# The two score passes of a fused attention kernel: 96 and 98 contraction rows in place of 128, and no clearing of the rows that fall away

## The edit

Both passes take slices of the stacks: the max pass rows 0 to 95, the score pass rows 0 to 97. The four transfers of zeros at the end of each `load_stack`, the tile they read, and the memsets of rows 96 to 127 are gone; the ones in the key stack are written as 32-bit words that hold two bf16 ones. The semaphore counts follow.

```diff
+TWO_ONES = float(np.array([0x3F803F80], np.uint32).view(np.float32)[0])
-PRESETS = 3 + 3 * GROUPS + 2 + 2
+PRESETS = 2 + GROUPS + 2 + 2
-        no_max = sb("no_max", [2, S], BF16)
...
-                for i in range(GH):
-                    sp.dma_start(stack[0][g][STACK:STACK + 2, i, :], no_max[:, :]).then_inc(stack_loaded[g], 16)
...
-                nc.tensor.matmul(scores[step % RING][:, 0:w], stack[1][g][:, i, P * kb:P * (kb + 1)],
-                                 stack[0][g][:, i, q0:q0 + w], start=True, stop=True).then_inc(scores_ready, 1)
+                nc.tensor.matmul(scores[step % RING][:, 0:w], stack[1][g][0:STACK + 2, i, P * kb:P * (kb + 1)],
+                                 stack[0][g][0:STACK + 2, i, q0:q0 + w], start=True, stop=True)\
+                    .then_inc(scores_ready, 1)
...
-                    pe.wait_ge(stack_loaded[g], 16 * 16 * (b + 1))
+                    pe.wait_ge(stack_loaded[g], 16 * 12 * (b + 1))
...
-                    last = nc.tensor.matmul(bank[:, i, :], stack[0][g][:, h0 + i, P * qb:P * (qb + 1)],
-                                            stack[1][g][:, h0 + i, k0:k0 + kw],
+                    last = nc.tensor.matmul(bank[:, i, :], stack[0][g][0:STACK, h0 + i, P * qb:P * (qb + 1)],
+                                            stack[1][g][0:STACK, h0 + i, k0:k0 + kw],
...
-            nc.vector.memset(no_max[:, :], 0.0).then_inc(presets_ready, 1)
-            for z in range(2):
-                for g in range(GROUPS):
-                    nc.vector.memset(stack[z][g][STACK:P, :, :], 0.0).then_inc(presets_ready, 1)
-            dve.wait_ge(presets_ready, PRESETS - GROUPS)
             for g in range(GROUPS):
-                nc.vector.memset(stack[1][g][STACK:STACK + 2, :, :], 1.0).then_inc(presets_ready, 1)
+                nc.vector.memset(stack[1][g][STACK:STACK + 2, :, :].bitcast(F32), TWO_ONES).then_inc(presets_ready, 1)
```

## The computation

```python
q = _rope(split_heads(x @ Wq.T), pos); k = _rope(split_heads(x @ Wk.T), pos); v = split_heads(x @ Wv.T)
score = jnp.einsum('bqd,bkd->bqk', q, k)              # head size 16, 1024 x 1024
score = jnp.where(causal[None], score, -jnp.inf)
attn = jax.nn.softmax(score / jnp.sqrt(jnp.float32(D_K)), axis=-1)
out = jnp.einsum('bqk,bkd->bqd', attn, v)
...
x = x + _L0_attn_ref(_layernorm(x, axis=-1), L0_attn_Wq, L0_attn_Wk, L0_attn_Wv, L0_attn_Wo)
x = x + _L0_ffn_ref(_layernorm(x, axis=-1), L0_ffn_rhs)
```

## The kernel as it stood

| What | Value |
|---|---|
| Median of 3 runs (lowest, highest) | 1544.14 us (1538.02, 1544.98) |
| The profiled execution's own time | 1541.68 us |
| Its span in the profile | 1539.2 us |
| Mean granted TensorE clock | 0.953 of full speed |
| Busy: TensorE matmul, weight load | 1243.8 us (81%), 544.5 us (35%) |
| Busy: VectorE, ScalarE, GpSimd | 997.8 us (65%), 894.1 us (58%), 795.2 us (52%) |
| Mean DMA traffic | 92 GB/s |

### Profiler output for the unedited kernel

How to read it: one execution, slowest core, us unless ns; L and a number is a source line. 1 busy time by engine, 2 the same in 40 slices (tenths; PEclk the granted TensorE clock), 3 DMA queues, 4 the chain that set the end, 5 groups by cost and what they waited for, 6 DMA issues and landing times.

```text
span 1539.2 us, 30193 instructions
## 1 busy us (share of the span) xinstructions
PE 1243.8 (81%) x7925; PEld 544.5 (35%) x8064; DVE 997.8 (65%) x1960; ACT 894.1 (58%) x1985; POOL 795.2 (52%) x822
## 2 busy tenths in 40 slices
PE   4369998898888888888887988888888988989754
PEld 2123333343433334343333433333343433434212
DVE  6477665767666766767666676576757686677604
ACT  2107665757556675666656575575755666666743
POOL 3682828374561928447291654718375381921212
PEclk9789999999999999999999999999999999999986
DMA  3356273634527164551735346271554527261121
GB/s 129 86 111 94 66 114 94 120 78 79 115 82 140 46 105 103 100 115 51 123 102 103 90 74 120 79 136 52 93 108 96 110 60 130 74 130 16 38 56 50
DMA packets 108310, 141.28 MB, mean 92 GB/s; under 512 B 18160, under 2 KB 70640, under 8 KB 108144
## 3 DMA queue, kind: packets, MB, share of 16 engines
q1 hardware_dynamic: 105072, 138.73, 43.1%
q10 hardware_dynamic: 3072, 0.53, 0.2%
HBM read 78.38 MB, written 34.60 MB: 73 GB/s over the span
## 4 chain that ended last, share of the span: by engine, by line
PE 48%; issue 11%; DVE 11%; ACT 9%; SPq 7%; DMA 6%; POOL 5%; ACTq 2%; DVEq 0%; POOLq 0%
PE o_bank L561 12%; PE scores L544 11%; PE max_bank L579 9%; PE side_bank L598 6%; DVE maxima L834 4%; ACT probs L708 4%; SPq L388 4%; PE side_bank L613 4%; PE side_bank L603 3%; DMA stack_q<-no_max 3%; PE max_bank L576 3%; ACT xn L772 2%; POOL parts L1107 2%; DVE ff_out L948 1%; DVE res L896 1%
## 5 line engine op out<-in xcount | busy, mean ns | idle before, releaser
L834 DVE TENSOR_REDUCE maxima<-max_bank 128x1 f32<-128x512 f32 (+4 forms) x1248 | 759.7, 644 | 455.7 <-PE max_bank L579 398.0
L708 ACT ACTIVATE probs<-scores 128x512 f32<-128x512 f32 (+3 forms) x1536 | 672.9, 492 | 433.5 <-PE scores L544 356.5
L544 PE MATMUL scores<-stack_q,stack_k 128*128 128x512 bf16 (+3 forms) x1460 | 476.7, 332 | 79.7 <-ACT probs L708 58.3
L1132 POOL TENSOR_SCALAR_AFFINE_SELECT probs<-probs 128x512 f32<-128x512 f32 x256 | 165.8, 648 | 555.2 <-ACT probs L708 554.3
L579 PE MATMUL max_bank<-stack_k,stack_q 128*128 128x512 bf16 (+3 forms) x1473 | 437.7, 334 | 8.1 <-DVE maxima L834 5.0
L561 PE MATMUL o_bank<-probs,v_unit 128*32 128x512 f32 (+3 forms) x3072 | 333.3, 507 | 15.8 <-POOL probs L1132 8.3
L544 PEld LDWEIGHTS scores<-stack_q,stack_k 128*128 128x128 bf16 x1536 | 149.5, 99 | 387.5 <-ACT probs L708 254.6
L576 PE MATMUL max_bank<-mask,ident_b 128*128 128x128 bf16 (+2 forms) x736 | 182.8, 248 | 59.7 <-DMA stack_q<-no_max 29.6
L579 PEld LDWEIGHTS max_bank<-stack_k,stack_q 128*128 128x128 bf16 x1536 | 151.6, 100 | 107.9 <-DVE maxima L834 28.7
L576 PEld LDWEIGHTS max_bank<-mask,ident_b 128*128 128x128 bf16 x736 | 72.9, 99 | 143.2 <-DVE maxima L834 75.8
L561 PEld LDWEIGHTS o_bank<-probs,v_unit 128*32 128x32 f32 x3072 | 61.5, 109 | 132.7 <-issue 76.6
(11 more groups left out here) (78 smaller groups left out, 1084.8 us busy)
## 6 DMA issues: line engine op xcount, KB each, us to landing
stack_q<-q_scratch SPq DMA_DIRECT2D x192, 128.0 KB
stack_k<-k_scratch SPq DMA_DIRECT2D x192, 128.0 KB
q_scratch<-parts SPq DMA_DIRECT2D x32, 384.0 KB, 2.6
k_scratch<-parts SPq DMA_DIRECT2D x32, 384.0 KB, 2.5
xt<-x SPq DMA_DIRECT2D x8, 1024.0 KB, 5.8
swapped<-raw_q SPq DMA_DIRECT2D x64, 128.0 KB, 4.9
swapped<-raw_k SPq DMA_DIRECT2D x64, 128.0 KB, 2.2
attn<-o_raw SPq DMA_DIRECT2D x128, 64.0 KB
```

The source lines that it names most:

```text
L544: nc.tensor.matmul(scores[step % RING][:, 0:w], stack[1][g][:, i, P * kb:P * (kb + 1)], stack[0][g][:, i, q0:q0 + w], start=True, stop=Tru ...
L708: nc.scalar.activation(probs[ci % PROB_TILES][:, i, 0:w], scores[step % RING][:, 0:w], ACT.Exp, scale=float(DK) ** -0.5).then_inc(exp_done, 1)
L834: nc.vector.tensor_reduce(maxima[:, part, qb, h0:h0 + heads], bank, AX.X, ALU.max)\
L1132: nc.gpsimd.affine_select(out=block_, in_=block_, compare_op=ALU.is_ge, fill=zero, base=0, pattern=[[0, GH], [1, P]], channel_multiplier=-1)\
```

## Measured

New time over old: 1.0047, so close to no change.

| What | Before | After |
|---|---|---|
| Median of 20 runs (lowest, highest) | 1540.11 us (1536.93, 1546.15) | 1547.61 us (1543.45, 1552.42) |
| Ratio, 95% interval | | 1.0047 (1.0035 to 1.0059) |
| Profiled execution: its time, its span | 1541.68 us, 1539.2 us | 1549.45 us, 1547.7 us |
| Mean granted TensorE clock | 0.953 | 0.942 |

The changed kernel is 0.47% slower, some 7.5 us. The transfers of zeros are gone and the two passes use fewer rows, and the kernel lost time.

The account below looks back on a forecast made before the run. The matmul engine sets the sequences' pace where its queue is full; late stacks stop it elsewhere. Gains of 16 (stack wait) + 8 (clock) + 4 (masks, values) + 2 (prologue) = 30 us give 1514 us, range 1490 to 1572 us.

Parts of the forecast that it names:

- fewer rows buy nothing by themselves: Matmuls of the score and max passes: as many columns stream as before, so their duration stays; 0 us gained.
- the strongest way to the other side: TensorE's granted clock follows working rows too; 200 us at half clock adds 100 us, about 1610 us; slower 0.25.
- the wait of 16.5 us should go almost whole: TensorE's seven waits for stack-load zeros after the prologue: nearly all 16.5 us vanish; 16 us in the sum.
- The swaps start about 5 us earlier, the next stack's loads with them: Load queue, second half: without two zero blocks ahead, pair swaps for GpSimd and next stack loads start about 5 us earlier.
- The 4 us that were hoped for from earlier masks: GpSimd's earlier start frees masks and values sooner, perhaps 4 us in all.
- Some 8 to 10 us over seven sequences if the clock no longer falls: After each stack wait, clock 0.57 for 4 us; full clock saves about 1.7 us each; 8 us in the sum.
- The prologue's 2.5 us: The prologue's last landing comes about 2.5 us sooner; 2 us in the sum.
- the memsets were off the path: The memsets end long before their readers, so no gain was counted for removing them.

## Afterwards

### Why the prediction was wrong

The forecast was a gain of 30 us, to 1514 us; the kernel lost 7.5 us. Of this miss of some 37 us the larger part is a gain that did not come: with the transfers of zeros alone removed the kernel took 1537.88 us beside 1542.0, by the ratio of the runs 0.17% less (0.40% less to 0.07% more), some 3 us and not clear of none. The smaller part is a cost that the forecast put at nothing, and it decided the sign.

**What decided the sign: the granted clock fell more often with fewer rows.** With the rows alone changed and all transfers of zeros kept, the kernel took 1551.48 us beside 1542.0, 0.56% more (0.32 to 0.80%). The max pass of the prologue (the pass whose scores VectorE reduces to row maxima, there with nothing else on TensorE) shows the fall plainest: in the kernel before, with 128 rows, TensorE was busy 67% of 16.8 us and kept a clock of 1.00; in the changed one, with 96 rows, it was busy 75% of 6.7 us at 1.00 and then had 0.50 for over 19 us, though it was busy 18.35 of 19.30 us there. The two levels are 2.4 and 1.2 GHz. With the rows alone changed the same stretch ran at 0.50, and with the transfers alone removed at 1.00. The Trainium skill ("TensorE: Matmul & The Clock Gate", Part 1: The HAM clock gate) says that the clock is set by how busy TensorE has recently been. Read as a share of time, that would have granted the changed kernel at least what the kernel before was granted in this stretch, and the trace does not agree: 0.50 behind a busy share of 75%, 1.00 at 67%. The measurement decides: rows count as well.

**The size fits only in part.** After 120 us the changed kernel spends 125.8 us at the low level, the kernel before 105.9. At half clock 19.9 us do the work of 10, so some 10 us are lost if TensorE sets the pace throughout. From the first exponentials to the end the kernel before needs 1539.2 − 115.8 = 1423.4 us and the changed one 1547.7 − 113.9 = 1433.8 us, 10.4 us more; the prologue gave 1.9 us back. The same reckoning overshoots elsewhere: with the rows alone changed the low level lasts 139.5 us, which would cost 16.8 us, and the stretch took 1434.4 us, 11.0 more; with the max pass of the changed kernel cut to 66 rows it lasts 154.1 us, which would cost 24.1 us, and the stretch took 1433.3 us, 9.9 more. So the agreement in the changed kernel is partly luck: that the rows cost clock and time is shown, how much of the low clock ends in the time is not.

**The step that failed on the cost side: "fewer rows buy nothing by themselves".** The prediction took them for neutral; at full clock they are (0.38 us for 512 columns either way), but they cost clock. It named this as the strongest way to the other side, put its price at about 100 us (200 us of work at half clock), and gave a slower kernel a chance of 0.25; to a time within 0.5%, where the measured 0.47% falls, it gave 0.13. The runs showed 19.9 us more at the low level after the prologue, in short stretches, and a tenth of that price. So the likeliest case was put on the wrong side, and the loss on the other side was sized more than ten times too large.

**The step that failed on the gain side: "the wait of 16.5 us should go almost whole".** TensorE waits once per sequence for a stack (the queries and keys of a head group), 16.5 us after the prologue, and the prediction expected that to go with the transfers of zeros at the end of each stack load. It did not: 15.3 us of it remain in the changed kernel and 15.6 us with the transfers alone removed. The wait was put down to the zeros because they landed last. Before them in the queue stood twelve loads of 128 KB, 1.5 MB, during which the transfer engines were busy all the time (share 1.00, 151 GB/s). From the first of these loads to the end of the wait it took 14.3, 14.1 and 13.5 us in three sequences with the zeros and 13.1, 14.3 and 13.6 us in the changed kernel. Taking away the last small transfers changes the name of the wait and hardly its end.

**"The swaps start about 5 us earlier, the next stack's loads with them".** The swaps are the transfers that GpSimd's rotary embedding waits for. They did start 3.9 us earlier in the first sequence (224.70 instead of 228.63 us), but the stack load that follows on the same queue came only 1.6 us earlier (279.27 instead of 280.89 us), no more than the 1.9 us that the prologue had given. What the queue saved it spent waiting: its waits for outputs and queries from ScalarE and for stored reciprocals add up to 224.2 us in the kernel before, 311.3 us in the changed one, 299.7 us with the transfers alone removed and 234.2 us with the rows alone changed. The transfers that went are 32 blocks of some 2.5 us, about 80 us. GpSimd's own wait for the swaps fell only from 77.3 to 69.5 us. A queue that is ahead gains nothing where it waits for engines that are paced by something else. The 4 us that were hoped for from earlier masks shrank to a wait of TensorE for masked values of 7.0 us instead of 8.3, and with the transfers alone removed it was 8.4 us.

**"Some 8 to 10 us over seven sequences if the clock no longer falls" behind the stack wait.** One stretch was read, and multiplied by seven. In that stretch the fall did go. In the later sequences of the kernel before, the fall that recurs stands elsewhere, at 446.8 us for one, after a pause of 2.28 us in which TensorE waited for exponentials; the changed kernel has it too, at 445.7 us. The prediction had TensorE standing still for a late stack; the same view of the kernel before has it waiting 58.3 us in all for exponentials, against 29.6 us for the stacks:

```profile
PE scores L544 <- ACT probs L708: 58.3, 63, 3.3
```

**The prologue's 2.5 us came in**, nearly: the first max fill began at 80.27 instead of 82.44 us, and the sequences at 113.9 instead of 115.8 us; with the transfers alone removed the first max fill began at 81.03 us. That the memsets were off the path was right too: VectorE waited up to 54.3 us in their place.

### What to carry to other kernels

Rows of a matmul that hold only zeros can be worth keeping: in this kernel they cost no time at full clock and held the clock up in stretches with pauses, so look at the granted clock by stretch before you trim the contraction. The variant that kept the 128 rows and dropped the transfers had the lowest median here, 1537.88 us, though its gain over the kernel before is not clear of noise. A wait that ends on the last small transfer of a train belongs to the train; here, with the transfer engines busy throughout, removing the last ones changed the name of the wait and hardly its moment. Time saved on a queue shows up as longer waits on that queue where other engines pace it. And a stretch that is to be multiplied by the number of iterations has to be looked up in a second iteration first.

### What the runs showed of the hardware that was not expected

The clock held up on rows whose operands were zeros: in the kernel before, rows 98 to 127 of both stacks are cleared and still 92.0 to 108.8 us ran at 1.00, while passes over 96 rows fell to 0.50 in the same pass. It is the rows that the instructions name, not products other than zero, that made this difference; the matmul and its weight load both named fewer, and which of them counts was not separated. Which of the two passes costs more of the clock inside a sequence was not tried.
